# Packed scores for all heads, q low parts written across partitions from PSUM, and new orders on all engines, in an attention and feed-forward kernel

### What does this kernel compute?

```python
def ref(x, ctx):                       # x, ctx: (16, 128, 1024) f32
    q = layernorm(x) @ Wq + bq         # 32 query heads of 32
    k = ctx @ Wk + bk                  # 8 key heads of 32
    v = ctx @ Wv + bv                  # 8 value heads
    w = softmax(q @ k.T / sqrt(32))    # 4 query heads share one key head
    x = x + (w @ v) @ Wo + bo
    z = layernorm(x)
    z = concat([z[:, :819], -4 * z[:, 819:]])
    return x + scale * (z @ kernel)    # kernel holds zeros and ones
```

### What was edited?

The block-diagonal K is gone. Both halves use a packed K (`kpk[0]`, `kpk[1]`), in which a pair of heads lies in 64 partitions and the same heads' high parts once more in the other 64, and each of the 16 units takes four matmuls of 256 columns. The low part of q is no longer moved: `q_out` computes it in two instructions of 64 partitions, each of which reads the bank on its own 64 partitions and writes to the other 64. `k_copy` makes the duplicate of K in two copies of 64 partitions for each half. ScalarE writes the high part of q twice for both halves. Transposed probabilities have two banks and two buffers. The second half's q uses two banks in turn, and the projection, the transposes and the feed-forward product have other banks. The q products of j = 0 go through single k steps in any order of groups; a low part can be split in two halves on either engine. bq, bk, bv and the scale come in one load (128 partitions x 267 columns) on the SyncE queue, in the middle of the loads, in place of three loads by ScalarE's queue at the start. The load of bo waits for the first half of q alone, the load of the feed-forward weights for all of q. All five step tables are new. Cut to its core:

```diff
     qy = at("qy", [P, J, G, 2, TOK], F32R, R_QY)
-    kbd = at("kbd", [P, NB, 2, U4, P], F32R, R_KBD)
-    kpk = at("kpk", [P, NB, 2, 2, 2, P], F32R, R_KBD + 8 * KB)
+    kpk = [at(f"kpk{j}", [P, NB, 2, 2, 2, P], F32R, R_KPK + j * 8 * KB) for j in range(J)]
     x_raw = [at(f"x_raw{b}", [P, D], F32, R_X + b * 4 * KB) for b in range(NB)]
     pr = [at(f"pr{i}", [P, U4, P], F32, R_X + i * 2 * KB) for i in range(PR)]
-    pt = at("pt", [P, U4, G, P], F32, R_PT)
+    pt = [at(f"pt{i}", [P, U4, G, P], F32, r) for i, r in enumerate((R_PT, R_KVX + 40 * KB))]
     raw = [at(f"raw{i}", [P, D], F32, R_RAW + i * 4 * KB) for i in range(RAW)]
     kvx_raw = [at(f"kvx_raw{k}", [P, KVX], F32, R_WQ1 + k * KVX * 4) for k in range(KC)]
-    WO_A = 6
+    WO_A = 5
     wo_a = at("wo_a", [P, WO_A, 2, D], F32R, R_KVX)
     wo_b = at("wo_b", [P, KC - WO_A, 2, D], F32R, R_WQ0)
-    ffn_s = at("ffn_s", [P, KC, D], F16, R_WQ0 + 16 * KB)
+    ffn_s = at("ffn_s", [P, KC, D], F16, R_WQ1 + 16 * KB)
     x2 = [at(f"x2_{b}", [P, D], F32, R_WQ1 + b * 4 * KB) for b in range(NB)]
     xn2 = [at(f"xn2_{b}", [P, D], F32, R_WQ1 + (8 + b * 4) * KB) for b in range(NB)]
-    bo_s = at("bo_s", [P, D], F32, R_WQ1 + 16 * KB)
+    bo_s = at("bo_s", [P, D], F32, R_WQ0 + 24 * KB)
     xnt = [at(f"xnt{b}", [P, 2, KC, P], F16, R_XT + b * 4 * KB) for b in range(NB)]
-    q_low = [const(f"q_low{i}", [P, TOK], F32R) for i in range(3)]
     v_s = const("v_s", [P, NB, KV], F32)
...
-    q_bank = [bank[4:8], [bank[3], bank[4], bank[5], bank[6]]]
-    score, prob_t, y_bank = bank[0:3], bank[3], bank[4]
-    o_bank = [[bank[7], bank[6]], [bank[5], bank[1]]]
-    x2t_bank = [[bank[2], bank[3]], [bank[4], bank[0]]]
-    ffn_bank = [[bank[6], bank[7]], [bank[2], bank[3], bank[1]]]
+    q_bank = [bank[4:8], [bank[4], bank[5], bank[4], bank[5]]]
+    score, prob_t, y_bank = bank[0:3], [bank[3], bank[6]], bank[7]
+    o_bank = [[bank[4], bank[5]], [bank[0], bank[1]]]
+    x2t_bank = [[bank[2], bank[3]], [bank[4], bank[5]]]
+    ffn_bank = [[bank[6], bank[7]], [bank[2], bank[3], bank[0]]]
...
+    def lo_count(table, i, part):
+        pieces = [step for step in table if step[0] == "split_lo"]
+        return max((n + 1 for n, (_, chunk, h, halves) in enumerate(pieces)
+                    if chunk == i and (part is None or halves == 1 or h == part)), default=0)
+    def wait_split(engine, *chunks, part=None):
+        wait(engine, raw_lo_pool, max(lo_count(POOL_STEPS, i, part) for i in chunks))
+        wait(engine, raw_lo_dve, max(lo_count(DVE_STEPS, i, part) for i in chunks))
...
-    def k_part(u, j, part):
-        return kbd[:, :, part, u, :] if j == 0 else kpk[:, :, u % 2, part, u // 2, :]
-    def neighbour(u):
-        return slice((u ^ 1) * HD, ((u ^ 1) + 1) * HD)
-    def place(j, u):
-        return u if j == 0 else u % 2 * 2 + u // 2
+    def half(tile):
+        return slice(tile * 2 * HD, (tile + 1) * 2 * HD), slice((1 - tile) * 2 * HD, (2 - tile) * 2 * HD)
+    def k_block(u, j, part):
+        return kpk[j][u * HD:(u + 1) * HD, :, u // 2, part, u % 2, :]
...
+            def load_cols():
+                sp.dma_start(cols_s[:, :], cols).then_inc(const_loaded, 16)
...
-            act.dma_start(bqk_s[:, :], bqk).then_inc(const_loaded, 16)
-            act.dma_start(bv_s[:, :], bv.partition_broadcast(P)).then_inc(const_loaded, 16)
-            act.dma_start(scale_s[:, :], ffn_scale.partition_broadcast(P)).then_inc(const_loaded, 16)
...
             def q_out(j, g):
                 act.wait_ge(q_done, q_count(j, g))
                 act.wait_ge(const_made, N_CONST_MADE)
                 m = j * G + g
-                if j == 0:
-                    act.activation(qy[:, j, g, HI, :], q_bank[j][g][:, 0:TOK], ACT.Identity,
-                                   bias=bq_d[:, m:m + 1]).then_inc(q_hi, 1)
-                else:
-                    act.activation(qy[:, j, g, :, :], q_bank[j][g][:, 0:TOK].unsqueeze(1).broadcast_to([P, 2, TOK]),
-                                   ACT.Identity, bias=bq_d[:, m:m + 1]).then_inc(q_hi, 1)
+                act.activation(qy[:, j, g, :, :], q_bank[j][g][:, 0:TOK].unsqueeze(1).broadcast_to([P, 2, TOK]),
+                               ACT.Identity, bias=bq_d[:, m:m + 1]).then_inc(q_hi, 1)
...
             def k_out(j):
-                dve.wait_ge(const_loaded, 16 * N_CONST_DMA)
+                dve.wait_ge(const_loaded, 16)
                 for u in range(U4):
                     rows = slice(u * HD, (u + 1) * HD)
                     dve.wait_ge(k_hi, U4 * j + u + 1)
-                    hi = k_part(u, j, HI)
+                    dve.scalar_tensor_tensor(
+                        out=k_block(u, j, LO), in0=k_bank[j][rows, 0:TOK].rearrange("p (b k) -> p b k", b=NB),
+                        scalar=cols_s[rows, C_BK + j:C_BK + j + 1], in1=k_block(u, j, HI).bitcast(F32),
+                        op0=ALU.add, op1=ALU.subtract).then_inc(k_low, 1)
+            def k_copy(j):
+                dve.wait_ge(k_hi, U4 * (j + 1))
+                for tile in range(2):
+                    own, other = half(tile)
+                    last = dve.tensor_copy(
+                        kpk[j][other, :, tile, HI, :, :].rearrange("p b s k -> p b (s k)"),
+                        kpk[j][own, :, tile, HI, :, :].rearrange("p b s k -> p b (s k)"))
+                last.then_inc(k_ready, 1)
+            def v_out(b):
+                dve.wait_ge(const_loaded, 16)
+                dve.wait_ge(kv_done, J + b + 1)
+                dve.tensor_tensor(v_s[:, b, :], v_bank[b][:, 0:KV], cols_s[:, C_BV:C_BV + KV],
+                                  ALU.add).then_inc(v_ready, 1)
+            def q_out(j, g):
+                dve.wait_ge(q_hi, q_count(j, g))
+                m = j * G + g
+                for tile in range(2):
+                    own, other = half(tile)
                     last = dve.scalar_tensor_tensor(
-                        out=k_part(u, j, LO)[rows, :, :],
-                        in0=k_bank[j][rows, 0:TOK].rearrange("p (b k) -> p b k", b=NB),
-                        scalar=bqk_s[rows, J * G + j:J * G + j + 1],
-                        in1=hi[rows, :, :].bitcast(F32), op0=ALU.add, op1=ALU.subtract)
-                    if j == 1:
-                        last = dve.tensor_copy(hi[neighbour(u), :, :], hi[rows, :, :])
-                    last.then_inc(k_ready, 1)
-            def v_out(b):
-                dve.wait_ge(const_loaded, 16 * N_CONST_DMA)
-                dve.wait_ge(kv_done, J + b + 1)
-                dve.tensor_tensor(v_s[:, b, :], v_bank[b][:, 0:KV], bv_s[:, :], ALU.add).then_inc(v_ready, 1)
-            def q_out(j, g):
-                dve.wait_ge(q_hi, q_count(j, g))
-                dve.wait_ge(const_made, N_CONST_MADE)
-                m = j * G + g
-                dve.scalar_tensor_tensor(
-                    out=qy[:, j, g, LO, :] if j == 0 else q_low[g % 3][:, :], in0=q_bank[j][g][:, 0:TOK],
-                    scalar=bq_d[:, m:m + 1], in1=qy[:, j, g, 0, :].bitcast(F32),
-                    op0=ALU.add, op1=ALU.subtract).then_inc(q_ready, 1)
-            def q_move(g):
-                dve.wait_ge(q_ready, q_count(1, g))
-                for u in range(U4):
-                    last = dve.tensor_copy(qy[neighbour(u), 1, g, u % 2, :], q_low[g % 3][u * HD:(u + 1) * HD, :])
-                last.then_inc(q_moved, 1)
+                        out=qy[other, j, g, tile, :], in0=q_bank[j][g][own, 0:TOK], scalar=bq_d[own, m:m + 1],
+                        in1=qy[own, j, g, tile, :].bitcast(F32), op0=ALU.add, op1=ALU.subtract)
+                last.then_inc(q_ready, 1)
...
-                wait(dve, pv_done, n // G)
-                dve.tensor_copy(pt[:, :, n % G, :],
-                                prob_t[:, :].rearrange("p (u q) -> p u q", u=U4)).then_inc(pt_ready_dve, 1)
+                wait(dve, pv_done, n // G - 1)
+                dve.tensor_copy(pt[n // G % 2][:, :, n % G, :],
+                                prob_t[n % 2][:, :].rearrange("p (u q) -> p u q", u=U4)).then_inc(pt_ready_dve, 1)
...
-            def q_step(j, g, k):
-                for w_part, x_part in TERMS:
-                    last = pe.matmul(q_bank[j][g][:, 0:TOK],
-                                     wq_s[j][:, k // 2, w_part, k % 2, g * P:(g + 1) * P], xt[:, k, x_part, :],
-                                     start=k == 0 and (w_part, x_part) == TERMS[0],
-                                     stop=k == KC - 1 and (w_part, x_part) == TERMS[-1])
-                if k == KC - 1:
-                    last.then_inc(q_done, 1)
-            def q_pair(pair):
-                if pair == 0:
-                    pe.wait_ge(xt_ready, 2 * NB)
-                wait_split(pe, RAW_CHUNKS.index(("wq", 0, pair)))
-                for g in range(G):
-                    for k in (2 * pair, 2 * pair + 1):
-                        q_step(0, g, k)
-            def q_steps(g, k0, k1):
+            def q_steps(j, g, k0, k1):
                 for k in range(k0, k1):
```

(128 more changed lines are left out.)

204 lines of the change are left out of this document (104 added, 100 removed).

### What does the profiler show before the change?

How to read it: one execution, slowest core, us unless ns; L and a number is a source line. 1 busy time by engine, 2 the same in 40 slices (tenths; PEclk the granted TensorE clock), 3 DMA queues, 4 the chain that set the end, 5 groups by cost and what they waited for, 6 DMA issues and landing times.

```text
span 121.0 us, 1914 instructions; the slowest of 8 cores (115.8 to 121.0 us)
## 1 busy us (share of the span) xinstructions
PE 107.2 (89%) x672; PEld 87.8 (73%) x672; DVE 80.2 (66%) x135; ACT 63.4 (52%) x187; POOL 56.1 (46%) x56
## 2 busy tenths in 40 slices
PE   4913799999999949999799849999999999999991
PEld 4913699999999848997778646895885767546461
DVE  0043575878999996989999985945225777634332
ACT  2103525879997929989899870999110103003000
POOL 7602046587745502496435949589920550030000
PEclk9995557999999999999999977999999999999999
DMA  2847999999868538006499880000000000000422
GB/s 61 183 94 249 346 327 338 326 287 282 291 157 291 191 119 326 5 0 249 139 395 262 203 317 0 3 0 0 5 0 0 0 3 5 0 0 0 173 87 87
DMA packets 6521, 17.56 MB, mean 145 GB/s; under 512 B 880, under 2 KB 1392, under 8 KB 6512
## 3 DMA queue, kind: packets, MB, share of 16 engines
q1 hardware_dynamic: 5040, 15.21, 38.5%
q0 software_dynamic: 1040, 2.10, 5.8%
q10 hardware_dynamic: 432, 0.14, 1.0%
HBM read 15.34 MB, written 1.05 MB: 135 GB/s over the span
## 4 chain that ended last, share of the span: by engine, by line
PE 50%; DVE 22%; issue 9%; DMA 9%; ACT 6%; SPq 1%; POOL 1%; DVEq 0%; POOLq 0%
PE bank L851 13%; PE bank L882 11%; DMA kvx_raw<-kvx 9%; DVE qy L613 5%; PE bank L723 4%; PE bank L755 4%; PE bank L817 4%; PE bank L734 3%; PE bank L804 3%; PE bank L797 3%; DVE xn L658 2%; DVE nb L619 2%; DVE wq_s L549 2%; DVE kpk L591 2%; PE bank L748 2%
## 5 line engine op out<-in xcount | busy, mean ns | idle before, releaser
L414 POOL TENSOR_TENSOR pr<-pr,rsum 128x512 f32<-128x512 f32 x16 | 17.6, 1103 | 17.9 <-DVE rsum L626 17.9
L755 PE MATMUL bank<-xt,wq_s 128*128 128x256 f32 x192 | 25.5, 285 | 0.0
L499 ACT ACTIVATE pr<-bank,nb 128x128 f32<-128x128 f32 x64 | 22.7, 393 | 3.5 <-DVE nb L619 3.5
L755 PEld LDWEIGHTS bank<-xt,wq_s 128*128 128x128 f32 x192 | 24.2, 191 | 0.4
L851 PE MATMUL bank<-wo_a,qy 128*128 128x512 f32 x72 | 19.2, 401 | 0.0
L851 PEld LDWEIGHTS bank<-wo_a,qy 128*128 128x128 f32 x72 | 12.8, 188 | 3.9 <-issue 1.7
L499 ACT ACTIVATION_READ_ACCUMULATOR pr<-bank,nb 128x1 f32 x64 | 14.9, 233 | 0.0
L882 PE MATMUL bank<-ffn_s,xnt 128*128 128x512 f16 (+2 forms) x80 | 14.4, 337 | 0.0
L723 PE MATMUL bank<-kvx_s 128*128 128x256 f32 x48 | 9.3, 339 | 5.0 <-DVE kvx_s L549 5.0
L463 ACT ACTIVATE kvx_s<-kvx_raw 128x768 fp32r<-128x768 f32 (+2 forms) x9 | 7.0, 772 | 12.8 <-DMA kvx_raw<-kvx 12.8
L723 PEld LDWEIGHTS bank<-kvx_s 128*128 128x128 f32 x48 | 7.9, 237 | 5.8 <-DVE kvx_s L549 5.8
(11 more groups left out here) (67 smaller groups left out, 179.8 us busy)
## 6 DMA issues: line engine op xcount, KB each, us to landing
raw<-wq SPq DMA_DIRECT2D x8, 512.0 KB, 14.1
raw<-wo SPq DMA_DIRECT2D x8, 512.0 KB, 5.3
kvx_raw<-kvx SPq DMA_DIRECT2D x7, 384.0 KB, 11.0
ffn_s<-ffn_w POOLq DMA_DIRECT2D x1, 2048.0 KB, 10.1
x_raw<-x SPq DMA_DIRECT2D x2, 512.0 KB, 8.6
x<-x SPq DMA_DIRECT2D x2, 512.0 KB, 5.8
out<-x SPq DMA_DIRECT2D x3, 256.0 KB, 2.1
bo_s<-bo SPq DMA_DIRECT2D x1, 512.0 KB, 4.7
```

The source lines that it names most:

```text
L414: pool.tensor_tensor(pr[n % PR][:, :, :], pr[n % PR][:, :, :], rsum[n % 2][:, :].unsqueeze(2).broadcast_to([P, U4, P]), ALU.mult).then_inc ...
L499: last = act.activation(pr[n % PR][:, u, :], score[n % AHEAD][:, u * P:(u + 1) * P], ACT.Exp, bias=nb[n % AHEAD][:, u:u + 1], accum_out=su ...
L755: last = pe.matmul(q_bank[j][g][:, 0:TOK], wq_s[j][:, k // 2, w_part, k % 2, g * P:(g + 1) * P], xt[:, k, x_part, :], start=k == 0 and (w_ ...
```

### How long did it take before?

| | before |
|---|---|
| time, median of 3 | 123.32 us |
| span of the profiled execution, slowest core | 121.0 us |
| spans of the 8 cores | 115.8 to 121.0 us |
| TensorE (PE) busy | 107.2 us, 89% |
| VectorE (DVE) busy | 80.2 us, 66% |
| ScalarE (ACT) busy | 63.4 us, 52% |
| GpSimd (POOL) busy | 56.1 us, 46% |
| granted TensorE clock, mean of 70 to 80 us | 0.83 of full speed |
| granted TensorE clock, mean of 20 to 70 us | 1.00 of full speed |
| chain that ended last: PE, DVE, issue, DMA, ACT | 50%, 22%, 9%, 9%, 6% |

### What was expected?

TensorE was taken to set the pace, with VectorE nearly as full. Gains 1.8 + 1.9 + 1.1 + 0.5 less 1.2 made 4.1 us; with some lost to new waits, 119.8 us was forecast, range 116.8 to 123.2.

### What happened to the run time?

Change in run time: -4.9%.

The kernel after takes 117.19 us (median of 4 runs, 116.89 to 117.27), the kernel before beside it 123.62 us (122.39 to 124.49). The ratio is 0.951, 95% interval 0.941 to 0.962: 4.9% faster, about 6 us. Every ratio here is taken from the runs of both kernels in which no group of cores ran slower at a lower granted clock, so it can differ a little from the ratio of the two medians.

The account below looks back on a forecast made before the run.

Parts of the forecast that it names:

- The moves of q: Before the second eight units' scores: dropping sixteen VectorE moves, 7.3 us, removes TensorE's 1.9 us stop and 1.1 us of lower clock.
- The 1.1 us for the clock: After TensorE's second stop the granted clock falls, mean 0.83 between 70 and 80 us; slower score matmuls cost 1.1 us.
- The 3.5 us: Stretch of the moves: VectorE loses 7.3 us of moves, gets 3.8 us of extra q instructions, so gains 3.5 us net.
- The single load of constants: Loads of bq, bk, bv and scale made into one: counted as zero.
- The narrower scores of the first half: First eight units' scores: four narrow matmuls (0.47 us) replace three wide ones (0.69 us), 1.8 us less on TensorE.
- The charge of 1.2 us: Between 28 and 44 us, VectorE already full: four more q pieces (1.9 us) and duplicate k copies, charged 1.2 us.
- The second buffer, the banks and the tables: Attention: the second transposed-probability buffer and bank take out short stops, some 0.5 us gained.
- The stop before the first scores: TensorE idle 1.67 us before the first scores, waiting for VectorE; no gain granted there.
- The stretch after 93 us: The part of the kernel after 93 us: counted as zero.
- The strongest way to a slower kernel: First scores wait 3 us longer, clock falls, shared q banks stop TensorE again: 126 us; chance 0.12 of over 2% slower.

### Why was the prediction right in its direction, and where it was wrong?

The forecast was 119.8 us, 2.9% faster, in a range of 116.8 to 123.2; measured was 117.19 us, 4.9% faster (interval 3.8 to 5.9%). Part of that is luck. A part that was counted as zero brought 3 us, the new order, banks and buffers brought some 1.5 to 2 us where 0.5 was counted, and a part that was counted as a gain of 0.6 us cost about 2.8. These misses have different signs, and so the time still fell near the lower end of the range.

**What made the kernel faster: the constants' loads and the moves of q.** With these two parts of the change alone in the old kernel it took 117.16 us, ratio 0.940 (0.931 to 0.949), all of the gain of the whole change (0.951, 0.941 to 0.962).

**The moves of q (right in the stop, not shown for the clock).** The forecast was that the sixteen copies of 32 partitions on VectorE hold TensorE for 1.9 us before the second half's scores, and that the lower clock behind it costs 1.1 us more: 3.0 us. With the low part of q written straight to the other 64 partitions, and nothing else changed but the pairing of heads in the second half's K, the old kernel took 119.57 us instead of 123.70, ratio 0.969 (2.6 to 5.2 us by the interval). The 1.9 us stop, there on all eight cores, was gone on all eight, and the median core's span fell by 2.6 us. The 1.1 us for the clock was read from one core, the slowest; of the eight cores of the kernel before three show a granted clock under 1.00 between 60 and 80 us. Without the moves none does, but all eight then show one between 20 and 60 us, and the mean over the cores and runs is 0.952 against 0.951 before: a gain by the clock is not shown. The size of one instruction held: one of 64 partitions takes 484 ns where 470 were counted. The 3.5 us that the forecast took off VectorE in the stretch of the moves is a slip, as it charges there the four further q pieces of the first half too, which it counts again in the stretch before; the sum does not use it.

**The single load of constants (the step that failed).** It was counted as zero, and no reason was given; its bytes are indeed few, 0.13 MB beside 15 MB of loads. With that part alone the old kernel took 120.68 us instead of 123.70 (ratio 0.976, 0.963 to 0.988), and with the three early loads put back the new one took 120.44 instead of 117.19. What they cost is not bandwidth. With the three early loads on ScalarE's queue some of SyncE's issues get longer: on one core six K/V issues took 6.54 us with the three loads in the new kernel and 3.13 us in the new kernel as it stands. On the slowest core of the old kernel the DMA engines' share fell to 0.52 and 0.34 between 6 and 10 us, where it is 0.93 and 0.96 with the one late load, and in the median core the second chunk's products began at 13.8 us instead of 10.6. One load of 128 rows with the same bytes at the same place, by the same queue, cost nothing (117.23 us). Which of the three small loads does it stays open. The Trainium skill, Perfetto Trace Analysis, section "DMA Instruction — HWDGE (DVE, Sync)", says that the block that generates descriptors is shared by the sequencers that issue such loads and is locked for exclusive use, and that the profiled span of an issue includes the wait for that lock. That the spans grow beside loads of the other queue agrees with this. That the lock is what they wait for is not shown: ScalarE's three issues end at 2.09 us on the slowest core, and SyncE's first long issue starts after 3.0 us.

**The narrower scores of the first half (the second step that failed).** The forecast took 0.22 us off TensorE for each of eight units, 1.8 us, and charged 1.2 us for the extra work of VectorE, so it expected a net gain of 0.6. The 0.22 us is right: the four narrow matmuls take 0.47 us in the chain of the new kernel too. The net is wrong. With the first half's scores put back on the block-diagonal K, and the second half's left packed, the new kernel took 115.77 us, ratio 0.928 (0.917 to 0.940) against 0.951: packing them costs about 2.8 us net. Between the first scores and the last attention product TensorE stopped for 3.3 to 3.7 us on every core with the packed scores, and for 0 to 2.1 us with the wide ones. VectorE needs two instructions of 0.48 us for each of the first four q instead of one, and the second half's q products wait for the banks that it empties. Besides, one VectorE instruction of 0.68 us takes 1.6 us in the new kernel, on all eight cores, as it starts while a GpSimd instruction is running; how the 2.8 us divide between the two was not tried. The copy of the first K, which the charge also named, falls into time in which VectorE waits anyway. The charge of 1.2 us was too small and laid on the wrong place, between the first q products and the first scores. TensorE no longer stops there (0.05 us idle between 26.4 and 38.4 us), and the price came in many stops of 0.4 to 0.8 us behind it.

**The second buffer, the banks and the tables (0.5 us, not measured alone).** The new kernel with wide scores in the first half has a ratio of 0.928, the old kernel with the one late load and without the moves 0.940. The difference is 0.012 x 123.6 = 1.5 us and the intervals overlap; the median core's span is 111.3 us against 113.4 in the runs that the ratios are taken from, 2.1 us less. The stop before the first scores, for which the forecast granted nothing, goes with these parts: it is 1.2 to 3.2 us in the second of these kernels, and 0 on seven cores and 0.4 us on one in the first. So the packing is not what removed it. That these parts together help is likely, and how much each gives stays open.

**The stretch after 93 us (counted as zero).** From the first batch's feed-forward transposes to the end the median core takes 21.8 us before and 20.7 after, but after has six projection matmuls less to do there, 1.4 us at 0.23 us each. So there is no gain there beyond the work that was moved ahead.

**The strongest way to a slower kernel** was that the first scores wait 3 us longer for VectorE, and that the q banks shared by the second half stop TensorE again, to 126 us. The first half of that did not come, the second did, in the stops before the q products (0.79 and 0.55 us on the slowest core).

### What carries over to other kernels?

Look at the durations of DMA issues in the first microseconds before any byte count: where an issue of 0.4 us becomes one of 2 us while the DMA engines are half idle, pack the small constants on the host into one array of whole rows and load it once. Where a copy across partitions stands between a finished accumulation and the next product, let the instruction that empties the accumulation write to the right partitions itself. What it gains is what the consumer waited (here one stop of 1.9 us), and not the 7.3 us that the copies took. Before trading matmul columns for more instructions on another engine, look at which of the two is waiting there: here 1.8 us less work on TensorE made the kernel 2.8 us slower, and the block-diagonal form for the first half with the packed one for the second is the faster kernel.

### What did the runs show of the hardware?

- With three small loads on ScalarE's queue at the start, 0.13 MB, SyncE's first four K/V issues still took 0.4 to 0.7 us each, but the fifth 1.1 to 3.4 us instead of 0.4 to 0.6, and the DMA engines were busy for 0.52 and 0.34 of the time between 6 and 10 us on the slowest core. One load of the same bytes at the same place cost no time (117.23 us against 117.19).
- A VectorE instruction that reads 64 partitions of PSUM and writes to the other 64 takes 484 ns for 256 columns, the unshifted one of 128 partitions 470 ns, one of 32 partitions 480 ns. Here the number of instructions set the time, not that of the partitions.
- A VectorE instruction on 128x512 that took 0.68 us otherwise took 1.6 us (after) or 2.9 us (four cores with the wide scores) when a GpSimd instruction was running at its start; in all twelve cases it ended 0.55 us after that one. When GpSimd started 0.04 us after it, it took 0.69 us.
- In the kernel after, TensorE kept its upper clock through many stops of up to 0.8 us (granted 1.00 from 26 to 65 us). In the kernel before the stop of 1.9 us was followed by a lower clock on three cores, the slowest among them, and by none on the other five.
